# First MoE half: one list of 78 expert blocks with 16 early blocks, in place of two lists of 46

## The diff under test

The first MoE half (plan A) has one list of 78 blocks for both parts: the worst case of rounding up is counted once. The first 16 blocks (8 pairs) of the list are taken from full blocks of the first part alone. What is left of the first part's rows stands behind them, and the second part's rows first fill each expert's open block and then get blocks of their own. The positions of the second part are worked out ahead of the pairs, not between them. Shared tiles 4 and 5 run between the eighth and the ninth pair; tiles 6 and 7 stay behind the pairs and now come back to back at the opening of the retention. The adding of the first 16 columns is paced at four columns in three pairs. The second MoE half (plan B) keeps its two lists of 46 blocks, in one tensor.

```diff
+def blocks_for(columns):
+    return (columns * P * 2 + NE * (P - 1)) // P
+
+
+def plan_of(parts, front, tail, picked, batches, routes, groups, early):
+    first, done = parts[0] // SUB, blocks_for(parts[0])
+    if early:
+        nblks, pair0 = (early, blocks_for(sum(parts)) - early), (0, early // 2)
+    else:
+        nblks, pair0 = [blocks_for(n) for n in parts], (0, done // 2)
+    return Plan(parts, (0, parts[0]), (range(0, first), range(first, NT)), nblks, pair0, sum(nblks) // 2, front, tail,
+                NT - front, picked, batches, routes, groups, done // 2 + 5)
...
+PLAN_A = plan_of((16, 16), 4, 6, 8, (range(0, 4), range(4, 8)), SINGLE, SINGLE[0:4] + (range(4, 6), range(6, 8)), 16)
+PLAN_B = plan_of((16, 16), 3, 3, 6, (range(0, 4), range(4, 8)), (range(0, 4),) + tuple(range(t, t + 1) for t in range(4, 8)),
...
+    MIDS = range(FRONT, TAIL)
+    EARLY = PAIR0[1] if begins else 2 * NPAIRS
+    FIRST_DONE = COMBINE_FROM - 5
...
+        def combined_by(n):
+            if n < COMBINE_FROM:
+                return 0
+            return min(PARTS[0], (n - COMBINE_FROM + 1) * 4 // 3 if begins else n - COMBINE_FROM + 1)
...
+            if t in MIDS:
+                return (gu_ps, low_ps)[(t - FRONT) % 2]
+            if begins and t >= TAIL:
+                return (t_ps, low_ps)[t - TAIL]
...
+                if EARLY <= q < EARLY + XB:
+                    sp.wait_ge(s_gu_done, shared_past + TAIL - (q < EARLY + 2 and MIDS[-1] % 2))
+                    sp.wait_ge(halo_done, turned_past + TAIL)
...
+                if q == EARLY:
+                    for n in range(EARLY - LAG, EARLY):
+                        store_y(n)
+                    for n in range(EARLY, EARLY + XB):
+                        load_block(n)
+                if q + XB < NPAIRS and not EARLY <= q + XB < EARLY + XB:
                     load_block(q + XB)
-                if q >= LAG:
...
+                if n == EARLY - 1:
+                    evacuate(FRONT, True)
+                if n + 2 < NPAIRS and not EARLY <= n + 2 < EARLY + 2:
                     high_x(n + 2)
-                if n >= 1:
+                if n >= 1 and n != EARLY:
                     take_y(n - 1)
                 high_h(n)
-            evacuate(FRONT, True)
+                if n == EARLY - 1:
+                    take_y(n)
+                    for t in MIDS:
+                        if t + 1 in MIDS:
+                            evacuate(t + 1, True)
+                        shared_gate(t)
+                    high_x(EARLY)
+                    high_x(EARLY + 1)
...
+            def place_ranks(b, rank, limit, moved, base):
+                n = PARTS[b]
+                room = scratch[:, 0:n, 0:NE]
+                mine = slots[:, START[b]:START[b] + n, 0:NE]
+
+                def wide_by(v):
+                    return v.unsqueeze(1).broadcast_to([P, n, NE])
+
+                link(dve.tensor_tensor(room, rank, wide_by(limit), ALU.is_lt))
+                dve.tensor_tensor(mine, rank, wide_by(base), ALU.add)
+                link(dve.tensor_tensor(room, room, wide_by(moved), ALU.mult))
+                dve.tensor_tensor(mine, mine, room, ALU.add).then_inc(planned, 1)
...
+            def plan_second():
+                n = PARTS[1]
+                dve.wait_ge(pre_done, 2)
+                link(dve.scalar_tensor_tensor(nb_i[:, 0, :], pre(1)[:, n, :], float(P - 1), of_small(FREE), ALU.add, ALU.subtract))
+                link(dve.tensor_single_scalar(nb_i[:, 1, :], nb_i[:, 0, :], 7, ALU.logical_shift_right))
+                link(dve.tensor_scalar(of_small(ADDED), nb_i[:, 1, :], float(P), None, ALU.mult))
+                link(dve.tensor_tensor(spread2[:, 0, :, :], before.rearrange("p (a b) -> p a b", b=NE),
+                                       of_small(ADDED).unsqueeze(1).broadcast_to([P, NE, NE]), ALU.mult))
+                link(dve.reduce_sum(of_small(NEXT), spread2[:, 0, :, :], AX_X))
+                link(dve.tensor_scalar(of_small(NEXT), of_small(NEXT), small[:, ENDS, NE - 1:NE], None, ALU.add))
+                dve.tensor_tensor(of_small(ADDED), of_small(ADDED), of_small(NEXT), ALU.add)
+                link(dve.tensor_tensor(of_small(BASE), of_small(NEXT), of_small(FREE), ALU.subtract))
+                link(dve.tensor_tensor(of_small(MOVED), of_small(OPEN_AT), of_small(BASE), ALU.subtract))
+                place_ranks(1, pre(1)[:, 0:n, :], of_small(FREE), of_small(MOVED), of_small(BASE))
...
-                shared_product(2)
-                for n in range(7, 13):
+                soften(1)
+                for n in range(6, 8):
                     low_weights(n)
-                shared_product(3)
-                soften(1)
-                add_shared(1)
                 share(1)
                 run(choose(1, 0))
-                add_shared(2)
                 run(choose(1, 1))
                 mark(1)
-                for n in range(13, PIECES):
+                add_shared(0)
+                plan_second()
+                run(place(1))
+                shared_product(2)
+                for n in range(8, 11):
                     low_weights(n)
+                add_shared(1)
+                shared_product(3)
+                for n in range(11, PIECES):
+                    low_weights(n)
+                add_shared(2)
                 add_shared(3)
                 later = rest()
...
+                if n == EARLY - 2:
+                    run(later)
+                if n == EARLY - 1:
+                    for t in MIDS:
+                        shared_product(t)
+                        if t > FRONT:
+                            add_shared(t - 1)
+                    low_x(EARLY)
+                    low_x(EARLY + 1)
+                    add_shared(MIDS[-1])
+                for c in range(combined, combined_by(n)):
+                    combine(c)
+                combined = combined_by(n)
             def finish(columns):
...
+                if n == EARLY - 1 and MIDS:
+                    down(n, at_w[n])
+                    for t in MIDS:
+                        if t + 1 in MIDS:
+                            turn(t + 1, True)
+                        shared_in(t)
+                        if t > FRONT:
+                            shared_down(t - 1)
+                    turn_x(EARLY)
+                    turn_x(EARLY + 1)
+                    shared_down(MIDS[-1])
...
-            turn(5)
-            into(4)
-            into(5)
-            pe.wait_ge(late.sh_done, 1)
-            yield
-            turn(6)
-            down(4)
-            freed(pe, "first_full")
+            turn(7)
             into(6)
-            turn(7)
-            down(5)
-            pe.wait_ge(late.sh_done, NT - 1 - LATE_FROM)
+            into(7)
             yield
             down(6)
-            yield
-            pe.wait_ge(late.shared_added, NT - 1 - LATE_FROM)
-            yield
-            pe.wait_ge(late.xT_done, NT - 1 - LATE_FROM)
-            pe.wait_ge(late.halo_done, NT - 1 - LATE_FROM)
-            pe.wait_ge(held["last_in"], 32)
-            gate_products(pe, 7)
-            yield
-            up_products(pe, 7).then_inc(late.s_gu_done, 1)
+            pe.wait_ge(late.sh_done, NT - LATE_FROM)
             yield
             down(7)
             yield
             pe.wait_ge(late.shared_added, NT - LATE_FROM)
+            yield
```

More of the change, by code:

```diff
@@ L51 @@
 CLEAR = 8
[L52 to L59, removed]
-SINGLE = tuple(range(t, t + 1) for t in range(NT))
[L63 to L66, removed]
+Plan = namedtuple("Plan", "parts start tiles nblks pair0 npairs front tail late picked batches routes groups combine_from")
+def blocks_for(columns):
[8 more added lines that the diff above has]
+                NT - front, picked, batches, routes, groups, done // 2 + 5)
+SINGLE = tuple(range(t, t + 1) for t in range(NT))
+PLAN_A = plan_of((16, 16), 4, 6, 8, (range(0, 4), range(4, 8)), SINGLE, SINGLE[0:4] + (range(4, 6), range(6, 8)), 16)
+PLAN_B = plan_of((16, 16), 3, 3, 6, (range(0, 4), range(4, 8)), (range(0, 4),) + tuple(range(t, t + 1) for t in range(4, 8)),
+                 (range(0, 4), range(4, 6), range(6, 8)), 0)
+BLOCK_ROWS = max(sum(plan.nblks) for plan in (PLAN_A, PLAN_B))
+CHUNK = 31
 NL = 2
@@ L113, in moe @@
     ends = not begins
-    PARTS, START, TILES_OF, NBLKS, PAIR0, NPAIRS, FRONT, LATE, PICKED, BATCHES, ROUTES, groups, COMBINE_FROM = plan
+    PARTS, START, TILES_OF, NBLKS, PAIR0, NPAIRS, FRONT, TAIL, LATE, PICKED, BATCHES, ROUTES, groups, COMBINE_FROM = plan
     PMAX = max(PARTS)
-    own_rows = [rows[b][0:(NBLKS[b] + PARTS[b]) * P, :] for b in range(HALVES)]
+    MIDS = range(FRONT, TAIL)
+    EARLY = PAIR0[1] if begins else 2 * NPAIRS
+    FIRST_DONE = COMBINE_FROM - 5
+    CLEARED = (((0, 2 * FIRST_DONE), (BLOCK_ROWS, BLOCK_ROWS + PARTS[0])),
+               ((2 * FIRST_DONE, sum(NBLKS)), (BLOCK_ROWS + PARTS[0], BLOCK_ROWS + COLS)), ((sum(NBLKS), BLOCK_ROWS),))
+    WIDE = CHUNK if begins else max(NBLKS)
     with ExitStack() as ctx:
```

(120 more changed lines are left out.)

241 lines of the change are left out of this document (134 added, 107 removed).

## The computation

```python
x = x + 0.5 * ffn(layernorm(x))        # "a", the first MoE half
x = x + retention(layernorm(x))        # 2 layers: projection, retention of 16 heads, FFN
x = x + 0.5 * ffn(layernorm(x))        # "b", the second MoE half

def ffn(h):                            # 15 experts and one pass-through choice, top 2 of 16
    probs = softmax(h @ router_w + router_bias)
    top_w, top_i = top_k(probs, 2)
    norm_w = top_w / (sum(top_w) + 1e-06)
    combine = sum(one_hot(top_i, 16) * norm_w)
    routed = combine[:, 15:16] * h
    for e in range(15):
        routed += combine[:, e:e+1] * (silu(h @ gate_w[e]) * (h @ up_w[e]) @ down_w[e])
    gate = causal_conv1d(h, conv_w, taps=3)
    shared = silu(gate) * (h @ shared_up_w) @ shared_down_w
    return shared + routed
```

## Baseline

| what | value |
|---|---|
| median of 3 runs | 1388.06 us (1382.48 to 1388.2) |
| profiled execution, its own time | 1384.22 us |
| its span in the trace | 1382.4 us |
| PE busy | 1300.2 us (94%) |
| DVE busy | 990.0 us (72%) |
| ACT busy | 616.0 us (45%) |
| POOL busy | 573.5 us (41%) |

### Its profile

How to read it: one execution, slowest core, us unless ns; L and a number is a source line. 1 busy time by engine, 2 the same in 40 slices (tenths; PEclk the granted TensorE clock), 3 DMA queues, 4 the chain that set the end, 5 groups by cost and what they waited for, 6 DMA issues and landing times.

```text
span 1382.4 us, 30727 instructions
## 1 busy us (share of the span) xinstructions
PE 1300.2 (94%) x11824; PEld 1070.0 (77%) x11824; DVE 990.0 (72%) x2391; ACT 616.0 (45%) x1034; POOL 573.5 (41%) x460
## 2 busy tenths in 40 slices
PE   5869999788999999999998999999999999999997
PEld 2449988466888888888887888888788776799964
DVE  5756566689777777776786777887877787755745
ACT  4626655432433433433433523423433756666631
POOL 0545371643332332332433434354355337273535
PEclk9979999999999999999999999999999999999999
DMA  9978798731000000000101000000000039587845
GB/s 318 381 256 253 228 332 295 231 130 32 2 2 1 2 2 1 2 1 2 36 13 62 2 1 16 2 16 14 4 17 17 19 104 368 177 273 222 259 140 155
DMA packets 113867, 151.63 MB, mean 110 GB/s; under 512 B 12224, under 2 KB 96192, under 8 KB 113728
## 3 DMA queue, kind: packets, MB, share of 16 engines
q1 hardware_dynamic: 99328, 114.02, 24.9%
q0 software_dynamic: 12288, 33.57, 7.3%
q10 hardware_dynamic: 2112, 2.10, 0.5%
HBM read 78.21 MB, written 71.43 MB: 108 GB/s over the span
## 4 chain that ended last, share of the span: by engine, by line
PE 64%; DVE 11%; ACT 2%; issue 1%; POOL 1%; SPq 1%; DMA 0%; DVEq 0%; ACTq 0%
PE l_w_ps L83 10%; PE l_w_ps L85 9%; PE l_w_ps L84 9%; PE l_banks L2508 4%; PE l_rm_ps L2541 4%; PE l_banks L83 2%; PE l_banks L84 2%; PE l_banks L85 2%; DVE l_probs L2224 2%; PE l_rm_ps L2533 2%; PE b_gu_ps L83 2%; PE b_gu_ps L84 2%; DVE l_f_lo L2255 2%; PE b_t_ps L415 2%; PE b_gu_ps L85 2%
## 5 line engine op out<-in xcount | busy, mean ns | idle before, releaser
L2224 DVE TENSOR_TENSOR l_probs<-l_banks,l_past 128x512 f32<-128x512 f32 x256 | 160.1, 683 | 29.9 <-PE l_banks L2508 29.7
L1965 ACT ACTIVATE l_act_f<-l_w_ps,l_ffn_b 128x512 f32<-128x512 f32 x120 | 82.7, 689 | 155.4 <-PE l_w_ps L85 150.6
L83 PE MATMUL l_w_ps<-l_w_hi,l_f_hi 128*128 128x256 f32 x496 | 142.8, 288 | 2.5 <-DVE l_f_lo L2255 2.4
L84 PE MATMUL l_w_ps<-l_w_lo,l_f_hi 128*128 128x256 f32 x496 | 139.7, 282 | 0.0
L85 PE MATMUL l_w_ps<-l_w_hi,l_f_lo 128*128 128x256 f32 x496 | 139.6, 282 | 0.0
L83 PE MATMUL l_w_ps<-l_b_hi,l_w_hi 128*128 128x512 f32 x240 | 102.1, 425 | 1.8 <-POOL l_b_lo L2056 1.3
L2060 POOL TENSOR_TENSOR l_g_lo<-l_q,l_g_hi 128x1024 fp32r<-128x1024 f32 x16 | 39.1, 2447 | 151.6 <-ACT l_g_hi L1956 151.6
L2047 POOL TENSOR_TENSOR l_q_wide<-l_q,l_pair_mask 128x1024 f32<-128x1024 f32 x32 | 60.0, 1897 | 100.6 <-DVE l_q L2192 100.2
L804 POOL DMA_INDIRECT rows<-a_xn,a_pos_i x64 | 65.9, 1030 | 84.3 <-DMA rows<-a_zeros 40.3
L83 PEld LDWEIGHTS l_w_ps<-l_w_hi,l_f_hi 128*128 128x128 f32 x496 | 93.4, 188 | 6.9 <-issue 6.1
L2255 DVE TENSOR_TENSOR l_f_lo<-l_act_f,l_f_hi 128x512 fp32r<-128x512 f32 x128 | 85.5, 701 | 15.1 <-ACT l_f_hi L1966 15.1
(11 more groups left out here) (432 smaller groups left out, 3921.0 us busy)
## 6 DMA issues: line engine op xcount, KB each, us to landing
rows<-a_zeros SPq DMA_DIRECT2D x14, 1024.0 KB, 12.3
a_xb<-rows SPq DMA_DIRECT2D x46, 256.0 KB, 3.9
rows<-a_yb SPq DMA_DIRECT2D x46, 256.0 KB
b_xb<-rows SPq DMA_DIRECT2D x46, 256.0 KB, 3.4
rows<-b_yb SPq DMA_DIRECT2D x46, 256.0 KB, 3.4
a_w_in<-in_moe_w SPq DMA_DIRECT2D x15, 384.0 KB, 9.7
low_dram<-a_w_lo SPq DMA_DIRECT2D x15, 384.0 KB
b_w_lo<-low_dram SPq DMA_DIRECT2D x15, 384.0 KB
```

The costliest lines, as they stand in the source:

```text
L83: tensor.matmul(out, w_hi, x_hi, start=start, stop=False)
L84: tensor.matmul(out, w_hi, x_lo, start=False, stop=False)
L1965: nc.scalar.activation(act_f[:, f, :], hidden_ps(b, f), ACT.Gelu, bias=ffn1_b[:, b.layer, f:f + 1]).then_inc(act_done, 1)
L2224: dve.tensor_tensor(probs[c % 2][:, r * w:(r + 1) * w].rearrange("p (h n) -> p h n", n=P), banks[:, r, :].rearrange("p (h n) -> p h n", n= ...
```

## A guess before measuring

The prediction took TensorE to pace the first MoE half's pairs, with weight loads and shared tiles on the chain behind them. It summed 9 + 9.7 + 5.35 = 24 us gained, so 1364 us, range 1352 to 1378 us.

## On the chip

New time over old: 1.0034, so close to no change.

The changed kernel takes 1390.22 us in the median of 17 runs (1386.14 to 1393.64), the kernel before 1385.47 us in the median of 17 (1381.91 to 1388.2). The ratio is 1.0034, with a 95% interval of 1.0024 to 1.0043: 0.34% slower, about 4.7 us. The profiled execution has a span of 1388.0 us against 1382.4 us.

A forecast was written before the change was run, and what follows sets the result against it.

The forecast's parts named there:

- the 9.7 us that the forecast named: Retention's opening: a shared tile's products hold TensorE from 270.4 us until the first projection at 280.1 us; most would go.
- eight early pairs and two shared tiles fill that stretch roughly: First MoE half: this work roughly covers the second scatter, about 88 to 129 us, putting the ninth pair at about 139 us.
- 9 us of gain in the first half: First MoE half: the last pair's hidden transpose comes at 233 us against 242.0 us, 9 us gained.
- another 5.35 us: Retention's opening: another shared tile's gate products, 5.35 us on the chain at 301.1 us, go too.
- the opening's 15 us: Retention's opening: the forecast's two gains there, most of 9.7 us before the first projection and 5.35 us of gate products.
- The forecast's way to slower: First half: longer VectorE planning delays early pairs and second scatter; last pair 16 us later, about 1396 us if opening held back; 0.07.

## Afterwards

### Why the prediction was wrong

The forecast was 24 us faster, 1364 us; measured is 0.34% slower (1.0024 to 1.0043), 1390.22 us against 1385.47 us. The main cause: two shared tiles were moved from a stretch in which TensorE's time was nearly free to one in which it is the path. Between the pairs they take back what the seven pairs fewer save (119.7 us from the eighth pair to the last, against 119.4 us), and the opening, relieved of them, did not get shorter. In the kernel before, these two tiles' gate and up products ended at 263.7 us, while the last load that the retention's projection waits for landed only at 268.8 us. The opening is the stretch from the first load of the retention's weights to the second widening of the queries, an instruction in which GpSimd spreads them over the heads.

**What held.** Seven pairs are gone, and a pair costs 3.17 us, where 3.14 us was forecast. The second scatter follows the first, issuing from 90.55 to 131.3 us (forecast: 88 to 129 us). The first projection no longer waits for a shared tile's gate products: from the first load of the retention's weights it comes after 23.0 us in place of 32.4 us, nearly the 9.7 us that the forecast named. The products' own part in this is 7.1 us, by which they held the projection back in the kernel before after its operand was ready; the rest is that the last load it waits for landed 19.0 us after the first in place of 21.4 us.

**The step that failed first: "eight early pairs and two shared tiles fill that stretch roughly".** By this the forecast let the second scatter set the ninth pair, and the two tiles were never priced in the sum, though the chain of waits of the kernel before already showed 5.42 us for one tile's gate products alone. They take TensorE from 127.7 to 146.4 us, 18.7 us at full clock and nearly without a gap, and run 15 us beyond the scatter's last issue. The ninth pair's hidden transpose came at 149.1 us, where 139 us was forecast, and the last at 244.3 us, where 233 us was forecast and the kernel before had 242.0 us. So 9 us of gain in the first half became 2.3 us of loss (in further profiles the last one came at 247.1 and 247.4 us with the new list and at 244.5 us with the old ones). The account from the eighth pair to the last is even: 119.7 us with 31 pairs and two tiles, 119.4 us with 38 pairs. The other 1.9 us is that the eighth pair itself comes later (124.55 us against 122.65 us): the first moved tile's transposes (0.9 us) already stand ahead of it, and TensorE waits 0.63 and 0.84 us for VectorE's part of the seventh and the eighth pair.

With 10.3 us of the two tiles' gate and up products left out, the ninth pair came at 141.8 us, 7.3 us sooner, and only then did TensorE wait for a load, for 2.50 us; the kernel ran at 0.996 of the kernel before (0.9942 to 0.9977), some 10 us faster than the changed kernel. So the tiles held the pairs, not the scatter, and the tiles overran the room beside it by about 7 us of the 10 us that the ninth pair came late. The remaining 3 us is the scatter's later end and a longer way from it to the pair. From the eighth pair to the ninth it takes 24.5 us in the changed kernel's profile and 17.9 us with the tiles cut short. In two more profiles with the same code up to there it takes 26.2 us, as the granted clock over the first 8 us of the tiles is 0.78, where it is 1.00 in the first one. So the overrun is 7 to 8 us from pair to pair.

**The step that failed second: "most of these 9.7 us go", and another 5.35 us.** That was read from the chain of waits as if the next engine stood right behind it at the new time. In the kernel before, leaving out most of tiles 6 and 7's gate and up products in the opening brought only 0.1% (0.999, 0.9972 to 1.0007): behind the products stood VectorE's and GpSimd's work with almost the same end. In the changed kernel the 9.4 us won at the first projection shrink to 5.6 us at the first widening of the queries, where the down product and the addition of the last tile stand in front. They are gone at VectorE's first masking of the scores (45.1 us into the opening against 43.8 us), and 0.5 us is left at the second widening, which is no more than profiles of the same code differ by. The losses on the way are in the traces. The last columns' picks now come behind the widening, since GpSimd issues only 9 of 16 columns ahead of it, where it was 14; VectorE waits 2.09 and 1.07 us for them, ahead of the mask. One column's two additions take 1.68 and 2.00 us beside the widening, where others take 0.48 us. TensorE, with less to do, stands idle for 3.45 us ahead of the projection and 7.16 us ahead of the value projection. Soon after the first gap, and right behind the second, its granted clock is at the lower of its two levels, 1.2 GHz (0.50 from 275.2 to 277.9 us and from 297.8 to 302.3 us), a projection's product taking 0.43 us from one to the next in place of 0.23 us.

**The order against the amount.** With four columns' additions moved behind the first mask, the mask came 8.2 us sooner, the opening was 3.8 us shorter, and the kernel ran at 1.0004 of the kernel before (0.9991 to 1.0017). With TensorE's gaps filled by matmuls of no use, the opening was 1.6 us shorter at a ratio of 1.0019 (0.9998 to 1.0039), which does not part from the changed kernel's. So the order around the mask explains a part; the clock's part is seen in the trace but not shown in the time. VectorE is busy 40.7 of the 43.4 us from the first mask to the second widening (42.2 of 45.2 us before), so there is little to win there without taking work from it.

**The slow side.** The forecast's way to slower had the positions come too late for the second scatter. That did not happen; the loss came from work that was moved, which it did not consider. Its 1396 us lies between 1389 us, with all of the opening's 15 us kept, and 1404 us, with none; it was not worked out further.

**What stays open.** In the two profiles, 3.2 us of the 5.6 us of difference in span lie behind the second widening, where the retention runs the same work as before and the second MoE half keeps its lists. That stretch takes 1045.8, 1045.9, 1049.2 and 1049.5 us in four profiles of kernels with the changed list and 1045.7 and 1046.0 us in two with the lists of before. So a kernel with the changed list can run it as fast as before. Whether it runs it slower more often, and loses up to 2 us by that on average, was not settled. Over its 17 executions the changed kernel's time goes with the mean granted clock, from 1386.1 us at 0.982 to 1393.4 and 1393.6 us at 0.974. In the opening that clock is 0.80 against 0.94 before. How much of the 4.7 us is the clock's is not shown either, beyond what filling the gaps brought.

### What to carry to other kernels

Price work that is moved at its new place first: most of two tiles' gate and up products, left out in the opening, gave about 1.4 us; the same products, left out between pairs that TensorE paces, gave about 10 us. Time on a chain that ended last was only an upper bound for what its removal gave (10 us of products left out there, 1.4 us gained); before counting such time, look at when the next engines could have been ready, and leave the work out once to see. After such a move look again at the in-order queues: what waits at the head of a queue (a pick, an addition) is paid by everything behind it.

### What the runs showed of the hardware

- An addition on VectorE with two inputs in SBUF (128 x 256, fp32) took 1.68 and 2.00 us while GpSimd's widening of the queries ran (in three profiles with that order), and about 0.48 us otherwise, also beside GpSimd's issuing of picks. The Trainium skill, "SBUF — State Buffer", section "SBUF: two separate sides", has VectorE and GpSimd share one port pair: where a VectorE instruction has two SBUF inputs and a GpSimd instruction reads SBUF, the one that starts first keeps the pair to its end and the other waits. The trace agrees: each of the two additions took about as long as one of the two widening instructions (3.92 us for both).
- After TensorE's gap of 7.16 us its next 20 or so products were spaced at 0.21 us (297.83 to 302.27 us), at the lower of the clock's two levels, 1.2 GHz (granted clock 0.50), and later ones at 0.12 us; with the gap filled they were spaced at 0.12 us from the start. The mean granted clock of 281 to 300 us was 0.70 without and 1.00 with the filling.
